# Channel mixing of a spectral layer: weights stored by chunk, and another order of the column positions

## The diff under test

There are two edits, and an edit on the host that goes with the first.

The weights arrive in one array `w`, already ordered as chunk, partition (input channels of both tensors), mode, output channel. `Wc` takes the same order (v, m, o). So the weights of a chunk are one transfer with 32 KB in a row for each of 128 partitions, and a prefetched piece (8 modes) one transfer with 2 KB in a row; before it was two transfers with runs of 512 B each time. The wait on `w_in` counts 16 for a transfer in place of 32 for two. The moving operand of a matmul is now 64 elements side by side.

In `mix`, the loops over j and n change places: a bank's 32 matmuls go to the positions 0, 32, 64, 96, 0, 32 and so on, in place of eight at one position before the next. Their number, operands, banks and semaphores stay.

```diff
@@ -50,7 +29,7 @@
 CB = 512 // C
 NB = MY // CB
 WI = 16
-WO = C // WI
+WM = CH // WI
 D = 64
 K = 1024
 NP = K // 2
@@ -119,7 +98,7 @@
         eng.wait_ge(sem, count)
 
 
-def program(nc, x, w1, w2, emb, c_fh, c_fw, c_ih, c_iw, c_id, c_gm, c_rm, out):
+def program(nc, x, w, emb, c_fh, c_fw, c_ih, c_iw, c_id, c_gm, c_rm, out):
     spec = nc.dram_tensor("spec", [B, C, MX * MY], F32, kind="Internal").ap()
     mixed = nc.dram_tensor("mixed", [NG, MX, CG * MY], F32, kind="Internal").ap()
     table = nc.dram_tensor("table", [NP, ROW], F32, kind="Internal").ap()
@@ -129,7 +108,7 @@
     spec_g = spec.rearrange("b (g i) (x y) -> (b g) x i y", i=CG, y=MY)
     spec_c = spec.rearrange("b c m -> c b m")
     mixed_b = mixed.rearrange("(b g) x f -> b g x f", b=B)
-    w_m = [w.rearrange("i o x y -> i o (x y)") for w in (w1, w2)]
+    w_c = w.rearrange("c p (m o) -> p c m o", m=CH)
 
     with ExitStack() as ctx:
         def sb(name, shape, dt=F32):
@@ -188,7 +167,7 @@
         Fs = sb("Fs", [2 * MX, 4, CG * MY])
 
         arena = sb("arena", [P, 2 * C * CH])
-        Wc = arena[:].rearrange("p (v o m) -> p v o m", v=2, o=C)
+        Wc = arena[:].rearrange("p (v m o) -> p v m o", v=2, o=C)
         taken = [0]
 
         def from_arena(*dims):
@@ -276,10 +255,9 @@
             for tile, src in consts:
                 sp.dma_start(tile[:], src).then_inc(consts_in, 16)
 
-            def load_weights(c, v, outs=slice(0, C)):
-                for n in range(2):
-                    sp.dma_start(Wc[64 * n:64 * n + 64, v, outs],
-                                 w_m[n][:, outs, bass.ds(c * CH, CH)]).then_inc(w_in[v], 16)
+            def load_weights(c, v, modes=slice(0, CH)):
+                sp.dma_start(Wc[:, v, modes], w_c[:, bass.ds(c, 1), modes].rearrange(
+                    "p c m o -> p (c m) o")).then_inc(w_in[v], 16)
 
 
             def group_a(g):
@@ -306,11 +284,11 @@
             body_a(0)
             body_a(1)
             for v in range(2):
-                load_weights(v, v, slice(0, WO))
+                load_weights(v, v, slice(0, WM))
             with sp.Fori(2, WI + 1) as i:
                 body_a(i)
                 for v in range(2):
-                    load_weights(v, v, bass.ds((i - 1) * WO, WO))
+                    load_weights(v, v, bass.ds((i - 1) * WM, WM))
             with sp.Fori(WI + 1, NI) as i:
                 body_a(i)
             for r in range(-1, U // 2):
@@ -478,16 +456,16 @@
 
             def mix(i, v):
                 c = 2 * i + v
-                need(pe, w_in[v], 32 * (WI + i))
+                need(pe, w_in[v], 16 * (WI + i))
                 need(pe, m_x, c + 1)
                 for bk in range(NB):
                     need(pe, m_ev, NB * (c - 2) + bk + 1)
                     hold(pe, "pe", i)
-                    for j in range(KX):
-                        for n in range(CB):
+                    for n in range(CB):
+                        for j in range(KX):
                             m = j * MY + bk * CB + n
                             last = nc.tensor.matmul(bank[NB * v + bk][32 * j:32 * j + 2 * B, n * C:(n + 1) * C],
-                                                    Xb[:, v, m], Wc[:, v, :, m], start=True, stop=True,
+                                                    Xb[:, v, m], Wc[:, v, m], start=True, stop=True,
                                                     tile_position=(0, 32 * j))
                     last.then_inc(m_mm, 1)
 
@@ -1087,13 +1065,19 @@
     return [np.ascontiguousarray(a, dtype=np.float32) for a in (fh, fw, ih, iw, np.eye(P), gm, rm)]
 
 
+def laid_out(w1, w2):
+
+    both = np.stack([np.asarray(w).reshape(C, C, NCH, CH) for w in (w1, w2)])
+    return np.ascontiguousarray(both.transpose(3, 0, 1, 4, 2).reshape(NCH, 2 * C, CH * C))
+
+
 def kernel(x, L0_conv_weights1, L0_conv_weights2, L1_conv_embeddings):
     import concourse.bacc as bacc
     from concourse.bass_utils import run_bass_kernel_spmd
 
     nc = bacc.Bacc("TRN2", target_bir_lowering=False, num_devices=1)
-    given = [x, L0_conv_weights1, L0_conv_weights2, L1_conv_embeddings] + shape_constants()
-    names = ["x", "w1", "w2", "emb", "c_fh", "c_fw", "c_ih", "c_iw", "c_id", "c_gm", "c_rm"]
+    given = [x, laid_out(L0_conv_weights1, L0_conv_weights2), L1_conv_embeddings] + shape_constants()
+    names = ["x", "w", "emb", "c_fh", "c_fw", "c_ih", "c_iw", "c_id", "c_gm", "c_rm"]
     arrays = {n: np.ascontiguousarray(a) for n, a in zip(names, given)}
     args = [nc.dram_tensor(n, a.shape, F32, kind="ExternalInput").ap() for n, a in arrays.items()]
     args.append(nc.dram_tensor("y", (B, C, H, W), F32, kind="ExternalOutput").ap())
```

## What the kernel has to compute

```python
def _L0_conv_ref(x, weights1, weights2):       # weights: 64 x 64 x 32 x 32
    x_dct = _dct1_2d(x)
    low = jnp.einsum('bixy,ioxy->boxy', x_dct[:, :, :m1, :m2], weights1)
    high = jnp.einsum('bixy,ioxy->boxy', x_dct[:, :, -m1:, :m2], weights2)
    out_ft = jnp.zeros((B, Cout, H, Wh), dtype=x.dtype)
    out_ft = out_ft.at[:, :, :m1, :m2].set(low)
    out_ft = out_ft.at[:, :, H - m1:, :m2].set(high)
    out_full = jnp.pad(out_ft, ((0, 0), (0, 0), (0, 0), (0, W - Wh)))
    return _dct1_2d(out_full)

x = x + _L0_conv_ref(_gn(x), L0_conv_weights1, L0_conv_weights2)
x = x + _L1_conv_ref(_gn(x), L1_conv_embeddings)   # nearest of 1024 codes for each 64 values
```

## Where the time went without the edit

| what | us |
|---|---|
| timed runs, median (lowest to highest) | 7052.71 (7044.49 to 7055.29) |
| the profiled execution, first to last instruction (its span; no other time of it is given) | 7063.4 |
| busy in that span: DVE, PE, POOL, ACT | 6502.3, 6410.4, 4788.5, 4723.1 |
| moved by DMA | 1075.92 MB, mean 152 GB/s |
| time that the DMA engines spent on SP's queue, as a share of 16 engines' span | 35.5% |

### Profiler output for the unedited kernel

How to read it: one execution, slowest core, us unless ns; L and a number is a source line. 1 busy time by engine, 2 the same in 40 slices (tenths; PEclk the granted TensorE clock), 3 DMA queues, 4 the chain that set the end, 5 groups by cost and what they waited for, 6 DMA issues and landing times. The chain is left out here.

```text
span 7063.4 us, 142290 instructions
## 1 busy us (share of the span) xinstructions
PE 6410.4 (91%) x25616; PEld 2523.4 (36%) x25616; DVE 6502.3 (92%) x19053; ACT 4723.1 (67%) x12193; POOL 4788.5 (68%) x4614
## 2 busy tenths in 40 slices
PE   7998799999999999899999999999999999999997
PEld 3457333333333333333333333333333333333332
DVE  7781399999999999999999999999999999999998
ACT  2341477777767777677777777777777776777775
POOL 0000277777777777777777777777777777777777
PEclk9898799999999999999999999999999999999999
DMA  7999466665656656566666656666666665666665
GB/s 247 293 297 174 90 143 143 147 143 141 147 137 144 142 143 148 140 143 142 146 143 143 141 145 144 143 145 141 146 142 144 146 142 138 143 145 145 143 142 119
DMA packets 1138992, 1075.92 MB, mean 152 GB/s; under 512 B 702944, under 2 KB 843040, under 8 KB 1138144
## 3 DMA queue, kind: packets, MB, share of 16 engines
q1 hardware_dynamic: 924640, 651.61, 35.5%
q0 software_dynamic: 196608, 411.30, 27.1%
q10 hardware_dynamic: 16896, 4.20, 0.3%
HBM read 722.32 MB, written 143.01 MB: 123 GB/s over the span
## 5 line engine op out<-in xcount | busy, mean ns | idle before, releaser
L1040 POOL DMA_INDIRECT arena<-table,idx x4096 | 4030.6, 984 | 1448.1 <-issue 1170.8
L728 ACT ACTIVATE arena<-bank 128x512 f32<-128x512 f32 x4096 | 2433.8, 594 | 1470.1 <-PE bank L558 1288.1
L558 PE MATMUL bank<-eh,t 128*128 128x512 f16 x8192 | 2486.7, 385 | 491.8 <-DVE mx L935 273.7
L935 DVE CUSTOM_DVE_ANT_0 arena<-bank,arena 128x512 f32<-128x512 f32 x4096 | 2765.4, 675 | 52.3 <-ACT arena L728 50.4
L945 DVE FIND_INDEX8 idx<-mx,arena 128x8 uint32<-128x512 f32 x4096 | 2805.6, 685 | 0.0
L558 PE MATMUL bank<-el,t 67*128 67x512 f16 x8192 | 2472.4, 383 | 0.0
L558 PEld LDWEIGHTS bank<-eh,t 128*128 128x128 f16 x8192 | 578.9, 98 | 2446.5 <-issue 1329.2
L558 PEld LDWEIGHTS bank<-el,t 67*128 67x128 f16 x8192 | 810.6, 99 | 990.8 <-issue 33.9
L1047 POOL TENSOR_TENSOR X<-X,arena 128x1024 f32<-128x1024 f32 x256 | 605.5, 2365 | 11.2 <-DVE arena L970 5.0
L523 PE MATMUL conv<-iw,Ts 64*128 64x512 f32 x1024 | 582.4, 649 | 0.0
L537 PE MATMUL bank<-arena,ident 128*128 128x512 f32 x1024 | 545.1, 613 | 5.0 <-ACT arena L708 4.6
(11 more groups left out here) (107 smaller groups left out, 4570.1 us busy)
## 6 DMA issues: line engine op xcount, KB each, us to landing
X<-x SPq DMA_DIRECT2D x512, 512.0 KB, 4.6
y<-X SPq DMA_DIRECT2D x256, 512.0 KB, 4.4
t<-t SPq DMA_DIRECT2D x512, 128.0 KB
arena<-table,idx POOLq DMA_INDIRECT x4096
arena<-w SPq DMA_DIRECT2D x12, 2048.0 KB, 22.7
arena<-w SPq DMA_DIRECT2D x64, 128.0 KB, 3.0
t<-YS SPq DMA_TRANSPOSE x512
spec<-Fs SPq DMA_DIRECT2D x256, 16.0 KB, 3.8
```

The source lines that it names most:

```text
L558: last = nc.tensor.matmul(bank[4 + place(k) % 2 if e else k % 4][:], tile[0:rows, g.buf2, k], codes[0:rows, e], start=rows == P, stop=rows ...
L728: nc.scalar.activation(R[:, k % 4], bank[4 + place(k) % 2][:], ACT.Relu).then_inc(b_rl, 1)
L935: V.tensor_tensor_reduce(out=Fm[:, k % 4], in0=bank[k % 4][:], in1=R[:, k % 4], scale=1.0, scalar=-3.0e38, op0=ALU.add, op1=ALU.max, accum ...
L1040: G.indirect_dma_start(out=q[:, g.buf2, k], out_offset=None, in_=table, in_offset=bass.IndirectOffsetOnAxis(ap=idx[:, g.buf2, k, 0:1], axis=0)
```

## Measured

The edit saved 1.0% of the run time.

The changed kernel takes 6977.2 us, the median of four runs from 6970.38 to 6987.07, against 7050.09 (7044.49 to 7055.29) for the kernel before, measured with it. The ratio is 0.990, with a 95% interval from 0.9886 to 0.9914. So it is faster by 72.9 us. The forecast was 6961, a gain of 92; the range 6905 to 7010 holds the result, the forecast's own range (6947 to 6974) misses it by 3 us.

What follows compares the result with a forecast made beforehand. DVE fills the untouched last stage; in mixing, weights end the wait last, PE a close second. Prefetch 32 us plus mixing 60 us made 92, from 7052.7 to 6961 us; range 6905 to 7010, own range 6947 to 6974.

Steps and rivals of the forecast that it cites:

- Term 1: First stage, weight prefetch: SP issues pieces faster, giving back 2.0 us in each of 16 iterations, 32 us in all.
- Term 2: Mixing stage, PE's chunk: four positions run beside each other, so a chunk takes 7.0 us instead of 21.55.
- the pitch does not follow the clock: PE in mixing: passes of one position start 0.11 us apart at any granted clock; colder PE costs a tenth at most.
- The rival that PE would not overlap: Mixing: something ahead of the array paces passes at 84 ns, PE bounds at 21.4 us a chunk; 6990 us, chance 0.14.
- the drained array: Rival, PE in mixing: each change of position empties the array, 51.2 us a chunk; slower at 7229 us, chance 0.06.
- the chunk of 14.1 us by strict order: Mixing: if matmuls start and end strictly in program order, a chunk takes 14.1 us and the end comes 7 us later.
- Term 3: Mixing period: with weights and PE faster, ACT's result stores pace all at 19.8 us; the stage's end comes 60 us earlier.
- I take the middle, 19.8 us: Mixing period chosen between 17.5 us (stores at their pace beside 2 KB rows) and 22.0 us (stores at a standstill).
- the rival in which stores stand still: Mixing: stores stop while weights flow, period 22.0 us, end 710.3, gain 46.6 + 32; 6974 us, chance 0.17.
- turns that are finer: DMA queues in mixing: counts beside 2 KB rows, 576 against 230, read as evidence against stores standing still.
- first M load near 697: Sign of being right: the first load of mixed modes, ending the mixing stage, comes near 697 us, against 756.94 before.
- The rival in which stores are not hindered: Mixing: DMA paces at 14.3 us a chunk, end 664.1, gain 92.8 + 32; 6928 us, chance 0.13.

Runs made afterwards that it cites:

- e1: From the changed kernel, new weights layout kept but the old order of positions restored (eight matmuls at one position, then the next); 6970.6 us.
- e2: From the kernel before, only the new order of positions, with the old weights layout and its two transfers of 512 B runs; 7029.5 us.
- e3: From the changed kernel, a chunk's weights in the mixing stage brought by 16 transfers of 2 KB rows instead of one of 32 KB rows; 6944.4 us.
- e4: From the changed kernel, mixed modes reordered so that a store is eight runs of 8 KB instead of 256 of 256 B; 6920.6 us.
- e5: From e4, a chunk's weights brought by 16 transfers of 2 KB rows instead of one of 32 KB rows; 6933.0 us.

## Afterwards

### Why the prediction was right, and where its sizes were off

**Term 1, right in where it starts, wrong in what it costs.** The gain is the layout's: e1 keeps all of the first stage's without the new order of positions, e2 has none of it (538.4). SP is held 1.00 us in place of 3.18, as forecast. The term then took what SP gives back, 2.0 us, for what an iteration gains, and the trace does not add up that way. The 16 iterations with weights take 270.6 us before and 232.2 after, 16.9 and 14.5 us each, a gain of 2.4. Of the 38.4 us in all, PE's waits for x are 13.5, or 0.8 an iteration, and its passes are 24.8, or 1.6 an iteration: they are 191 ns in the mean before (244.66/1280) and 172 after (219.87/1280), with the clock at 0.87 and 0.98. e1 and e2 go the same way: from 60 us to the end of their iterations with weights PE is busy 216.9 us at 0.99 and 241.5 at 0.89. The clock was in no term, and the 3.4 us an iteration (16.7 - 13.3) that the prediction put down to SP's order already held the slow passes. So the 32 that came near 40 is in part luck. No run separates SP's shorter hold from the weights' longer rows, which the DMA engines also move in less time: their share of the 16.9 us before is 0.91, 15.4 us, and of the 14.5 after 0.99, 14.4.

**Term 2, right in kind; the row it used does not hold for the new layout.** Four positions run beside each other; PE's chunk is 5.0 to 6.0 us undisturbed, 7.0 forecast. The step that was off is "the pitch does not follow the clock". That is so for weights that lie 512 B apart. Side by side, passes start 26.7 ns apart at a granted clock of 0.50 and 14.0 ns apart at 1.00, or 107 and 56 ns for one of four positions (from start to start in the trace; the counts of the two short stretches take in passes cut by their edges). The old pitch of 110 ns was the operand's stride, and only the lower level (0.50 of 2.4 GHz is 1.2) comes near it now. e1 gains from that without the new order: 49 ns a pass (12.57/256) in place of 84. It moved the end by nothing, as PE is not last. And 110/4 = 27.5 ns is not what four positions reach under the old layout: e2 has 37 ns, and its whole chunk at 681.03 us takes 9.51 us. That the forecast 7.0 came near the measured 5 to 6 is luck in part, since the other edit changed the pitch. The rival that PE would not overlap, and the drained array, both fall with e2's 37 ns a pass, and so does the chunk of 14.1 us by strict order.

**Term 3, right in its mechanism, wrong in its size.** Stores did become what is late next, and they pace ACT, PE and SP in the way the prediction described. The step that failed is "I take the middle, 19.8 us". It set the end at 156 us behind the first matmul (697.1 - 541.1), and the stage took 175.5, more than the 169 of the rival in which stores stand still (710.3 - 541.1). The middle lay between two paces in packets a us, 77 and nothing. So the rival with a chance of 0.17 is the one that came true. But the rows held a quantity that hardly changes with the row's length: the quotient of the two queues' packets, 1.9 before beside 512 B rows, 2.5 beside 2 KB rows, 2.1 in e3 at 2 KB, 2.0 to 2.7 after at 32 KB. By that quotient a chunk's 128 rows let 128/2.5 = 51 of 2048 store packets pass, 2.5%, which is a standstill. The counts of the earlier trace rows were used in the prediction against the standstill ("turns that are finer"); they are evidence for it, because a turn is a row.

The Trainium skill (DMA: Bandwidth & Descriptors, Queues, rings and completion order) has an engine drain a packet of some 9 to 17 descriptors from one ring before it switches. The trace shows finer turns, 1.9 to 2.7 rows to one store; with rows of 32 KB that is enough for the same result.

The remaining 6 us over that rival are in its period. Where no weights flow, chunks of stores follow each other at 13.4 us after (636.60 to 650.05): 9.3 us of issues and 3.6 of copies, one behind the other. From the first store to the first load of mixed modes it is 168.3 us; eight times 13.4 are 107, so six chunks of weights added 61, 10.2 us each, about their whole flow. Weights and stores shared next to nothing: a chunk with weights costs 13.4 + 10.2 = 23.6 us, where the rival had 11.3 + 10.7 = 22.0. Its 10.7 us for the stores (3.0 + 7.7) left out ACT's copies, which stand between one chunk's issues and the next; all periods of the prediction put them at nothing.

**Sum.** The two errors have opposite signs, +8.5 and -19.6 us, and with the 2.5 of the last stage they give the 78.4 of the spans in place of 92. By medians it was 72.9. That they offset each other is luck. One sign was also worked out wrongly: "first M load near 697" leaves out term 1's 32 us; by the prediction's own sum it is 665, and the load came at 676.05.

The rival in which stores are not hindered, with DMA as the bound, had a stage of 123 us (664.1 - 541.1). It falls for the change, and e4 shows what it needs: stores in 8 KB runs, then the stage is 126.6 us.

What the change left on the table is measured too: the same weights layout and order with stores of 8 KB runs (e4) is 57 us faster than the changed kernel, and e3, which changes only how the weights are cut, 33 us.

### What to carry to other kernels

When one queue's rows are made longer while another queue stores short ones, count the other queue's turns: take the quotient of the two queues' packets in a window where both are busy, and ask how many packets the slower one gets through in the new number of rows. Here a pace in packets a us could not be carried over to another row length, and the quotient could (1.9 to 2.7 from 512 B to 32 KB). Then look for who stands behind the starved queue's issues: here an engine's copies did, and the cure was to lengthen the short runs (e4), which gained more than shortening the long ones (e3).

When a late operand makes PE wait, price the granted clock behind the wait too: in the first stage the slow passes cost more than the waits themselves.

### What the runs showed that had not been expected

- PE stands still in the middle of a chunk without waiting for any operand: 5.32 us at 514.97 after, while weights in 32 KB rows flow, and 2.92 and 3.19 us later in the same loop pass; in e4 5.59, 4.30 and 6.34 us. Each ends 1.3 to 1.6 us after one instruction packet (queue q8, as in the DMA rows above) is through, and in later passes of the loop there is none. That fits an instruction fetch that is held up beside full DMA engines. Whether the rows' length matters is open: with 2 KB rows the same places cost 2.31, 0.56 and 2.39 us in e3, but 4.50, 2.63 and 2.39 in e5, and e2 has 4.72 and 2.14 us beside 512 B runs. No run tried it by itself.
- A moving operand of 64 f32 that lie 512 B apart holds a column position 110 ns at either level of the clock when its neighbours are not fed in turn, and four in turn start 36 to 37 ns apart (e2). Side by side a position takes 107 ns at the lower level and 56 at the upper one, and four in turn start 26.7 and 14.0 ns apart.
